# A two-layer decoder on one core: ScalarE loads one shared function table by name, once per woven stage

## The diff under test

Ahead of the ScalarE stream of each woven stage one instruction loads the table set that has exp, ln, copy, identity and relu. A table load written by hand takes the place of every automatic one in the program, so these three are the only ones left, and the cross-attentions run with the table of the stage ahead of them.

```diff
--- before.py
+++ after.py
@@ -1180,6 +1180,7 @@
 
     @block.scalar
     def _(act):
+        nc.scalar.preload_act_table_set("natural_log_exp_and_others")
         for p in whole:
             p.setup_scalar(act)
         run_rounds(act, "scalar", parts, rounds)
```

## The computation

```python
# x: 16 x 56 x 512, ctx_4096: 16 x 1500 x 512, 32 heads of 16
x = _layernorm(x + _L0_attn_ref(x, ...))                   # causal self-attention
x = _layernorm(x + _L0_xattn_ref(x, ctx_4096, ctx_4096, ...))
x = _layernorm(x + _L0_ffn_ref(x, ...))                    # relu squared, experts; a layernorm inside
x = _layernorm(x + _L1_attn_ref(x, ...))
x = _layernorm(x + _L1_xattn_ref(x, ctx_4096, ctx_4096, ...))
x = _layernorm(x + _L1_ffn_ref(x, ...))                    # gated low-rank update

def _layernorm(x, axis=-1, eps=1e-05):
    m = jnp.mean(x, axis=axis, keepdims=True)
    v = jnp.var(x, axis=axis, keepdims=True)
    return (x - m) / jnp.sqrt(v + eps)
```

## The kernel as it stood

| what | before |
|---|---|
| time, median of 3 runs | 2596.53 us (2592.62 to 2597.39) |
| the profiled execution, time and span | 2593.29 us, span 2591.5 us |
| busy: TensorE, VectorE, ScalarE | 84%, 56%, 49% of the span |
| table loads ahead of ln (L319) | 56, 1283 ns each, 71.8 us |
| table loads ahead of exp (L321) | 56, 1283 ns each, 71.8 us |
| waits for the norm's exp (L321) | VectorE: ff_x 29.7 us, sa_x 21.9 us, ff_f 19.8 us |
| exps of cross-attention (L1528) | 1536, 541 ns each |

### Profiler output for the unedited kernel

How to read it: one execution, slowest core, us unless ns; L and a number is a source line. 1 busy time by engine, 2 the same in 40 slices (tenths; PEclk the granted TensorE clock), 3 DMA queues, 4 the chain that set the end, 5 groups by cost and what they waited for, 6 DMA issues and landing times. The chain is left out here.

```text
span 2591.5 us, 53910 instructions
## 1 busy us (share of the span) xinstructions
PE 2171.0 (84%) x22810; PEld 1304.7 (50%) x22810; DVE 1448.1 (56%) x2164; ACT 1280.3 (49%) x2461; POOL 130.2 (5%) x174
## 2 busy tenths in 40 slices
PE   6999999999965888888767888887449999999965
PEld 4666666766641333333346666666314545554433
DVE  4344354344426888888423444444347777777535
ACT  3343343343422888888722333332207777777735
POOL 0011001001000000000000000000000000000000
PEclk9999999999986999999978888888659999999977
DMA  7555464464443343333150000000162333333120
GB/s 271 176 173 174 130 209 145 151 205 142 131 120 69 74 91 78 83 73 80 41 198 9 18 18 18 18 11 10 29 109 54 67 72 72 72 72 72 29 85 28
DMA packets 149736, 238.29 MB, mean 92 GB/s; under 512 B 77480, under 2 KB 91544, under 8 KB 149496
## 3 DMA queue, kind: packets, MB, share of 16 engines
q1 hardware_dynamic: 149496, 234.86, 33.9%
HBM read 151.56 MB, written 79.07 MB: 89 GB/s over the span
## 5 line engine op out<-in xcount | busy, mean ns | idle before, releaser
L1528 ACT ACTIVATE xa_p<-xa_sps 128x448 f32<-128x448 f32 (+1 forms) x1536 | 751.1, 541 | 347.1 <-PE xa_sps L1464 334.8
L1569 DVE TENSOR_REDUCE xa_mxp<-xa_mps 128x2 f32<-128x1000 f32 (+1 forms) x704 | 786.0, 1146 | 221.8 <-PE xa_mps L1411 172.4
L1464 PE MATMUL xa_sps<-xa_qst,xa_kst 50*128 50x224 f16 (+2 forms) x3072 | 358.3, 264 | 68.5 <-ACT xa_p L1528 66.4
L1411 PE MATMUL xa_mps<-xa_kst,xa_qst 48*128 48x500 f16 (+3 forms) x1536 | 296.6, 399 | 101.0 <-DMA xa_kst<-xa_const 90.5
L1450 PE MATMUL xa_ops<-xa_p,xa_v 128*32 128x224 f32 x6144 | 368.5, 358 | 0.0
L1464 PEld LDWEIGHTS xa_sps<-xa_qst,xa_kst 50*128 50x128 f16 (+2 forms) x3072 | 167.5, 98 | 337.8 <-ACT xa_p L1528 300.7
L1450 PEld LDWEIGHTS xa_ops<-xa_p,xa_v 128*32 128x32 f32 x6144 | 164.1, 109 | 156.1 <-issue 53.8
L213 PE MATMUL kv_vps<-kv_whi,kv_chi 128*128 128x256 f16 (+1 forms) x768 | 213.0, 277 | 12.5 <-ACT kv_vout L249 12.2
L213 PE MATMUL kv_vps<-kv_whi,kv_clo 128*128 128x256 f16 (+1 forms) x768 | 212.4, 277 | 2.1 <-issue 2.1
L213 PE MATMUL kv_vps<-kv_wlo,kv_chi 128*128 128x256 f16 (+1 forms) x768 | 212.6, 277 | 0.0
L285 DVE SCALAR_TENSOR_TENSOR kv_klo<-kv_kps,kv_khi 128x500 f16<-128x500 f32 x96 | 65.2, 679 | 229.4 <-ACT kv_khi L240 229.4
(11 more groups left out here) (167 smaller groups left out, 2562.3 us busy)
## 6 DMA issues: line engine op xcount, KB each, us to landing
kv_ctx<-in_ctxT SPq DMA_DIRECT2D x64, 750.0 KB, 9.5
scr_v<-kv_vout SPq DMA_DIRECT2D x32, 824.0 KB
xa_v<-scr_v SPq DMA_DIRECT2D x32, 824.0 KB
scr_k<-kv_khi SPq DMA_DIRECT2D x64, 375.0 KB
xa_kst<-scr_k SPq DMA_DIRECT2D x64, 281.2 KB, 4.0
xa_kst<-scr_k SPq DMA_DIRECT2D x32, 562.5 KB
scr_k<-kv_klo SPq DMA_DIRECT2D x32, 375.0 KB
scr_x<-sa_x SPq DMA_DIRECT2D x16, 256.0 KB
```

The costliest lines, as they stand in the source:

```text
L1411: mm = pe.matmul(mps[bank][row:row + n, 512 * r:512 * r + NP], qst[ut][b:b + CR, a0, cols], kst[ut][b:b + CR, a0, keys(part)], start=True, ...
L1464: mm = pe.matmul(sps[(n + r) % SR][0:rows_of(k), s * QG:(s + 1) * QG], kst[u][b:b + KR, a0, ch], qst[u][b:b + KR, a0, :], start=True, stop ...
L1528: nc.scalar.activation(p[0:rows, n % PR, :], sps[n % SR][0:rows, 0:QP], ACT.Exp).then_inc(p_sb, 1)
L1569: return nc.vector.tensor_reduce(dst, src, AX.X, ALU.max)
```

## Expected

ScalarE was taken to bound none of the woven stages, so only loads somebody waits for count. 11 + 28 + 3 + 6 + 10 = 58 us, less 4: 54 us, giving 2542 us, range 2528 to 2558.

## On the chip

The kernel now needs 2.2% less time.

The changed kernel takes 2538.84 us, median of 4 runs (2537.62 to 2540.12), against 2595.64 us for the kernel before (median of 4). The ratio is 0.9782, 95% interval 0.9765 to 0.9799: 2.2% faster, 56.8 us by the medians. The profiled executions span 2536.5 us and 2591.5 us, 55.0 us apart, and what follows divides these 55.0 us.

A forecast was written before the change was run, and what follows sets the result against it.

The forecast's parts named there:

- First woven stage: TensorE's 1.6 us a round wait for ScalarE's value-tile eviction, 12.2 us in all, nearly all comes back: 11 us.
- Second woven stage: TensorE's idle time before the third norm's tile shrinks 3.2 us a round: 28 us, plus 3 in first and last rounds.
- The clock: Second woven stage: with half the idle time, matmuls behind it regain some of 1.5 to 2 us a round, 6 us.
- Last stage: Fourth tile's normalisation starts 4.3 us sooner, nearly 4 us at kernel end, 2 us in two norms: 10 us.
- New waits: Whole kernel: 4 us subtracted from the 58 us for waits that take the place of those removed.
- The other side: Cross-attention's 1536 exps 10% longer from the shared table: 83 us against 54, 2625 us; chance of a slower kernel 0.02.
- A load's price: In every norm, ln and exp on ScalarE each carry their own table load of 1283 ns, 112 in all.

## Afterwards

### Why the prediction was right, and one term of it wrong

**The main cause.** What made the kernel faster is that the loads themselves no longer run at three places where somebody waited for ScalarE. With all 112 loads put back, each loading the shared table that was in force anyway, the kernel took 2590.5 us, against 2597.32 us for the kernel before on the same chip and about 2541 us there for the changed one: by the ratios, about 51 of the 57 us. The 6 us that are left were not traced to a cause.

**The size.** Forecast were 2542 us, within 2528 to 2558; measured 2538.84. About 141 us of loads were gone, and 55 us of the span. The forecast read this from waits and not from busy time, and that step held. The sum fits better than its terms, and that is in part luck: two stages came out 1 to 2.4 us above their terms, 4 us subtracted for new waits hardly showed, and the second woven stage with its clock stayed 7 us below.

**First woven stage, forecast 11 us, measured 13.4.** The step: TensorE's wait of 1.6 us a round for the eviction of a value tile goes away. It went entirely (12.2 us to none), and putting the loads back there alone restored the 12.2 us and made the stage 14.0 us longer. TensorE's busy time in this stage fell by 2.4 us as well (695.8 to 693.4), and other waits took about 1 us back.

**Second woven stage, forecast 28 + 3 us, and 6 us of clock on top; measured 29.8 in all.** The step: 3.2 us a round on the chain of the second and third norm of the feed-forward part, and 0.3 us for the norm of self-attention. TensorE's wait fell from 6.14 to 2.97 us, 3.17 us. Between the first and the last of the eight rounds, seven periods, 24.8 us came back; before and behind them 5.0 us. The 0.3 us did not show: a steady round became 3.4 us shorter, and the wait and the quicker work behind it (0.2 us) leave none of it. Loads put back in this stage alone made it 29.0 us longer.

**The clock, forecast 6 us: the term that failed.** The step: with half the idle time ahead of them, the transposes and matmuls lose less to the half-speed clock, of which 1.5 to 2 us a round may come back, and 6 us in all were counted. Transposes and matmuls behind the wait took 1.12 + 5.16 = 6.28 us before and about 0.82 + 5.23 = 6.05 us after, 0.2 us a round, 1 to 2 us in all. TensorE's clock fell all the same, only later. The windows of one round before (stretch, us, busy of each engine, granted clock as a share of full speed, DMA share, GB/s) begin when TensorE has just gone idle:

```profile
1533.70:1536.70 3.00, 0.00 (x0) 0.00 (x0) 1.91 (x3) 2.74 (x5) 0.00 (x0) 1.00 0.00 0
1536.70:1539.70 3.00, 0.00 (x0) 0.00 (x0) 1.00 (x5) 2.41 (x4) 0.00 (x0) 0.55 0.00 0
1539.77:1543.90 4.13, 4.13 (x8) 2.25 (x9) 1.23 (x2) 0.59 (x1) 0.00 (x0) 0.51 0.00 0
1543.90:1545.80 1.90, 1.90 (x7) 0.89 (x6) 0.00 (x0) 0.00 (x0) 0.00 (x0) 1.00 0.00 0
```

and of one round after:

```profile
1509.70:1512.60 2.90, 0.00 (x0) 0.00 (x0) 2.15 (x6) 0.59 (x3) 0.00 (x0) 1.00 0.00 0
1512.65:1513.30 0.65, 0.65 (x5) 0.50 (x5) 0.55 (x1) 0.00 (x0) 0.00 (x0) 0.76 0.00 0
1513.30:1517.20 3.90, 3.90 (x7) 1.80 (x7) 0.69 (x1) 0.00 (x0) 0.00 (x0) 0.60 0.00 0
1517.20:1518.40 1.20, 1.20 (x5) 0.48 (x4) 0.00 (x0) 0.00 (x0) 0.00 (x0) 1.00 0.00 0
```

Before, the clock went from 2.4 to 1.2 GHz while TensorE waited: 0.55 in the last 3 us of the wait, so some 2.7 us of the slow stretch were spent on nothing, and some 4 us of it met work. After, it is 1.00 all through the wait and falls when the work has resumed: the whole slow stretch meets work. Over the whole kernel TensorE's busy time did fall by 8.2 us (2171.0 to 2162.8), but only 1.0 us of that lies in the second woven stage, for which the term was meant; 2.4 us lie in the first and 2.5 us in the last.

**Last stage, forecast 10 us, measured 11.0.** The step: only VectorE's own normalisations may stand between the fourth tile's statistics and what follows, 4.3 us in the first round and nearly 4 us at the end, and 2 us come back in the norms whose tiles come from TensorE. In the first round the copies behind them began 1.89 us after the start of the last aggregate, instead of 6.76 us before, so 4.9 us came back; at the end of the kernel the last normalisation was at 2587.59 and is at about 2531.2, and it starts 1.5 us after the last aggregate instead of 6.4 us. Some 1.5 us of this went back into the stores: from the start of the last normalisation to the end of the span 3.9 us became 5.3, as SyncE now issues the stores of all four tiles one behind the other (eight issues, 3.42 us from 2530.33 on). Of the 2 us only 0.5 showed: TensorE's wait for those tiles was 4.8 us and is 4.3. In their place TensorE was busy 2.5 us less. With this stage left as it is in the changed kernel and loads put back elsewhere it took 100.3 and 101.8 us against 103.4, so the 11.0 is good to some 3 us.

**New waits, forecast 4 us.** The step subtracted 4 us for waits that would take the place of the old ones. Only small ones showed: 1.2 us more for the softmax weights (23.9 to 25.1 us), 1.3 us more for a DMA at the start of cross-attention 0 (40.1 to 41.4 us) and the 1.5 us of the stores. The first two differ by more between kernels with loads put back (22.0 to 27.5 and 40.9 to 43.4 us), so the change need not be their cause. The stretches without a norm sum to -0.8 us. The 4 to 5 us of clock that did not come and these 4 us nearly cancel, which is part of why the sum fits.

**The other side.** The forecast named dearer exps from the shared table as the way to a slower kernel (2625 us). They cost 540 ns against 541.

**A load's price.** The forecast took 1283 ns and nothing more. In the kernel before, a chain of norms runs at that price (ScalarE's timeline):

```profile
2528.17 1.28 ACT L321 ACT_TABLE_LOAD   x1
2529.47 0.20 ACT L321 ACTIVATE ff_rstd<-ff_lnv 128x1 f32<-128x1 f32 x1
2529.69 1.28 ACT L319 ACT_TABLE_LOAD   x1
```

From the start of a load to the start of the function behind it 1.30 us pass, and the second load begins 0.02 us after the exp ends. The Trainium skill, page "ScalarE: Activation LUTs", section "What ACT_TABLE_LOAD costs", gives about 1283 ns for the load, the same for every set, and about 1380 ns for a drain beside it, 2.66 us a switch to another set. The 1283 ns agree, for the shared set too; the drain doesn't appear in this case, and the measurement decides.

### What to carry to other kernels

A repeated table load is worth what the engine that waits for ScalarE loses, not what ScalarE spends: here 141 us of loads held 55 us. With only the half ahead of ln put back, where ScalarE waited for statistics anyway, the kernel took 2543.77 us, 3 to 4 us more; by subtraction some 47 us belonged to the half ahead of exp. Look for loads between two instructions that depend on each other, and for batches of such pairs with nothing between them. Don't add the clock to the gain when an idle stretch only gets shorter: see first, in the windows, whether the fall comes inside the wait or behind it.

### What the runs showed of the hardware that was not expected

- A load of the table set that is already in force takes 1283 ns like any other: with every load of the same set, 56 loads ahead of exp took 71.8 us.
- TensorE's clock can fall when work has resumed. After a wait of 2.97 us the clock was 1.00 throughout the wait, then 0.76 and 0.60 in the next 0.65 and 3.90 us of matmuls. A longer wait can therefore cost less than its length. With the loads ahead of ln put back, TensorE waited 3.58 us, and the transposes and matmuls behind it took 1.11 + 4.60 = 5.71 us; with 2.97 us of waiting they took 6.05 us, and with 6.14 us 6.28 us. Wait and work together are 9.29, 9.02 and 12.42 us, so 0.6 us more of waiting cost 0.3 us there, and a steady round lasted 61.4 us either way.
